# Attention scores from pairs of fp16 parts, two weight chunks rounded on GpSimd, context loaded in halves, and a residual entered by transposes

### What does this kernel compute?

```python
x = layernorm(x + attn(x, W_q, W_kv, W_o))        # B=2, S=256, D=256, 16 heads of 16; FFT, cumulated sum, inverse FFT
x = layernorm(x + xattn(x, ctx_2048, ...))        # 16 heads of 128, 4 KV heads
x = layernorm(x + ffn(x, w_gate, w_up, w_down))

def xattn(x, ctx, wq, wk, wv, wo, wk_ctx, wv_ctx, q_norm_w, k_norm_w):
    q, k, v = x @ wq, x @ wk, x @ wv
    q, k = rms_norm(q, q_norm_w), rms_norm(k, k_norm_w)
    k_ctx, v_ctx = rms_norm(ctx @ wk_ctx, k_norm_w), ctx @ wv_ctx      # 512 context rows
    q, k = rope(q), rope(k)
    scores = q @ concat(k_ctx, k).T / sqrt(128) + causal_mask
    return softmax(scores) @ concat(v_ctx, v) @ wo

def ffn(x, w_gate, w_up, w_down):                  # MX blocks of 32: weights to 4 bits, activations to 6 bits
    return mx_linear(silu(mx_linear(x, w_gate)) * mx_linear(x, w_up), w_down)
```

### What was edited?

Keys of the context, keys of the sequence and queries are kept as fp16 pairs. The high part comes from ScalarE (for the sequence's keys in a new job, k_seq_high); the low part is a subtraction, on VectorE for context keys and queries (k_low, q_low) and on GpSimd for the sequence's keys (k_seq_low). A scores product becomes three fp16 products. Banks of context keys are free only after k_low. Keys carry a factor of 16, which k_root takes out.

Chunks 4 and 5 of the FFN weights are rounded otherwise: ScalarE writes magnitudes of the whole chunk to SBUF in bf16 (pool_abs), VectorE applies the floor in place (mx_floor), and GpSimd does the addition and the rounding (pool_add, pool_round). VectorE still clips.

The context and its key weights are loaded and split in halves. The 4 products that put x into the sum of the first attention are marked as transposes. The load order and the four job lists are new; among others, combine_out stands ahead of the second projection, silu ahead of the first down_turn, q_turn 1 ahead of the first value products, high 0 ahead of the squares, and wv is loaded before wo and the last FFN chunk.

```diff
-    "ident", "rope_q", "ctx_t", "wk_ctx", "idft", "w_ot", "cum", "wv_ctx", "mask", "ffn0", "ffn3", "ffn1", "fold", "wq", "rope_k", "ffn2", "wk", "ffn4", "ffn5", "wv", "wo",
+    "ctx_t1", "rope_q", "ident", "ctx_t0", "idft", "wk_ctx0", "w_ot", "mask", "wk_ctx1", "cum", "wv_ctx", "ffn0", "ffn3", "ffn1", "ffn2", "wq", "wk", "rope_k", "ffn4", "wv", "fold", "wo", "ffn5",
...
+                elif what == "k_seq_low":
+                    pool.wait_ge(S["k_seq_high"], i + 1)
+                    g = slice(2 * i, 2 * i + 2)
+                    pool.tensor_tensor(k_seq_pair[:, 1, g], k_seq_t[:, g], k_seq_pair[:, 0, g], ALU.subtract).then_inc(S["k_seq_low"], 1)
...
+                elif what == "pool_add":
+                    pool.wait_ge(S["mx_floored"], i - BY_DVE + 1)
+                    pool.tensor_tensor(ffn[:, i], mx_mag[:, i - BY_DVE], ffn[:, i], ALU.subtract)\
+                        .then_inc(S["pool_added"], 1)
+                elif what == "pool_round":
+                    pool.wait_ge(S["pool_added"], i - BY_DVE + 1)
+                    pool.wait_ge(S["mx_back_done"], i - 1)
+                    pool.tensor_tensor(mx_q[:, i % 2], mx_mag[:, i - BY_DVE], ffn[:, i], ALU.subtract).then_inc(S["pool_rounded"], 1)
...
-                    act.activation(k_ctx_t[:, i], ps[:, k_bank[i]], ACT.Copy, scale=wk_scale).then_inc(S["k_ctx_out"], 1)
+                    act.wait_ge(S["wk_scaled"], 2)
+                    act.activation(k_ctx_t[:, 0, i], ps[:, k_bank[i]], ACT.Copy, scale=wk_scale).then_inc(S["k_ctx_out"], 1)
...
-                    act.wait_ge(S["split_low"], 1)
-                    act.copy(q_t[:, i * W:(i + 1) * W], ps[:, 4 + i]).then_inc(S["q_t_out"], 1)
+                    act.wait_ge(S["split_low_wk_ctx"], KD)
+                    act.copy(q_pair[:, 0, i * W:(i + 1) * W], ps[:, 4 + i]).then_inc(S["q_t_out"], 1)
+                elif what == "k_seq_high":
+                    act.wait_ge(S["k_seq_out"], i + 1)
+
+                    act.wait_ge(S["k_seq_done"], 2)
+                    g = slice(2 * i, 2 * i + 2)
+                    act.copy(k_seq_pair[:, 0, g], k_seq_t[:, g]).then_inc(S["k_seq_high"], 1)
+                elif what == "pool_abs":
+                    act.wait_ge(S["mx_unit_done"], i + 1)
+                    cut = ffn[:, i].bitcast(BF16).rearrange("p (n h) -> p n h", h=2)[:, :, 1]
+                    act.activation(mx_mag[:, i - BY_DVE], cut, ACT.Abs, scale=ROUND).then_inc(S["pool_abs_done"], 1)
...
+                if what == "k_low":
+                    dve.wait_ge(S["k_ctx_out"], i + 1)
+                    dve.scalar_tensor_tensor(out=k_ctx_t[:, 1, i], in0=ps[:, k_bank[i]], scalar=wk_scale, in1=k_ctx_t[:, 0, i],
+                                             op0=ALU.mult, op1=ALU.subtract).then_inc(S["k_low"], 1)
+                elif what == "q_low":
+                    dve.wait_ge(S["q_t_out"], i + 1)
+                    cols = slice(i * W, (i + 1) * W)
+                    dve.tensor_tensor(q_pair[:, 1, cols], ps[:, 4 + i], q_pair[:, 0, cols], ALU.subtract).then_inc(S["q_low"], 1)
...
+                elif what == "mx_floor":
+                    dve.wait_ge(S["pool_abs_done"], i - BY_DVE + 1)
+                    dve.tensor_scalar(mx_mag[:, i - BY_DVE], mx_mag[:, i - BY_DVE], 1.5 * ROUND, None, ALU.max).then_inc(S["mx_floored"], 1)
...
-                        pe.matmul(ps[:, 2 + i, k * P:(k + 1) * P], xt[:, k, i * P:(i + 1) * P], ident, start=(k == 0), stop=False)
+                        pe.matmul(ps[:, 2 + i, k * P:(k + 1) * P], xt[:, k, i * P:(i + 1) * P], ident, start=(k == 0), stop=False, is_transpose=True)
...
-                    last = pe.matmul(scores, keys, q_t[:, g * GW:(g + 1) * GW], start=True, stop=(kt != CT))
+                    for x, y in ((0, 0), (0, 1), (1, 0)):
+                        last = pe.matmul(scores, keys[:, x], q_pair[:, y, g * GW:(g + 1) * GW], start=(x == y), stop=(x == 1 and kt != CT))
```

More of the change, by code:

```diff
@@ L33 @@
 CHUNKS = 6
+BY_DVE = 4
 CW = 1024
@@ L38 @@
 WSCALE = 256.0
+KSCALE = 16.0
 ROUND = 2.0 ** 22
@@ L52 @@
 PE_ORDER = [
[L53 to L64, removed]
@@ new lines @@
+    ("spec_turn", 1), ("v_ctx", 0), ("v_ctx", 1), ("attn_out", 1), ("k_sums", 0), ("v_ctx", 2), ("x1_turn", 0), ("v_ctx", 3), ("x1_turn", 1),
+    ("q_project", 0), ("k_select", 0), ("k_seq", 0), ("q_project", 1), ("k_seq", 1), ("q_turn", 0), ("v_seq", 0), ("k_sums", 1), ("scores", 0),
+    ("scores", 1), ("k_select", 1), ("v_seq", 1), ("q_turn", 1), ("products", 0), ("scores", 2), ("scores", 3), ("scores", 4), ("products", 1),
+    ("scores", 5), ("scores", 6), ("products", 2), ("products", 3), ("products", 4), ("scores", 7), ("scores", 8), ("scores", 9), ("products", 5),
@@ new lines @@
+    ("scores", 10), ("scores", 11), ("products", 6), ("products", 7), ("products", 8), ("products", 9), ("scores", 12), ("o_turn", 0), ("scores", 13),
+    ("scores", 14), ("products", 10), ("scores", 15), ("products", 11), ("scores", 16), ("products", 12), ("products", 13), ("scores", 17),
+    ("products", 14), ("scores", 18), ("heads", 0), ("products", 15), ("scores", 19), ("products", 16), ("o_turn", 1), ("scores", 20), ("scores", 21),
+    ("products", 17), ("products", 18), ("scores", 22), ("products", 19), ("heads", 1), ("scores", 23), ("products", 20), ("products", 21),
@@ L67 @@
+    ("o_turn", 2), ("products", 22), ("products", 23), ("products_b", 18), ("heads", 2), ("o_turn", 3), ("products_b", 19), ("products_b", 20),
+    ("products_b", 21), ("products_b", 22), ("products_b", 23), ("heads", 3), ("o_turn", 4), ("fold", 0), ("heads", 4), ("warm", 1), ("down_turn", 0),
+    ("xq", 0), ("gate", 0), ("residual", 0), ("warm", 3), ("down_turn", 1), ("iq", 0), ("iq", 1), ("iq", 2), ("down", 0), ("iq", 3), ("down", 1),
+    ("down", 2), ("down", 3),
 ]
 ACT_ORDER = [
-    ("features", 0), ("square", 0), ("square", 1), ("high", 0), ("root", 0), ("features", 1), ("root", 1), ("high", 1), ("square", 2), ("m_out", 0),
@@ L70 @@
[L70 to L77, removed]
@@ L78 @@
-    ("silu", 0), ("root_table", 1), ("down_turn", 1), ("iq", 0), ("iq", 1), ("iq", 2), ("iq", 3), ("ln_root", 3),
+    ("features", 0), ("high", 0), ("square", 0), ("square", 1), ("k_scale", 0), ("root", 0), ("root", 1), ("high", 1), ("features", 1), ("high", 2),
+    ("m_out", 0), ("square", 2), ("high", 3), ("square", 3), ("root", 2), ("root", 3), ("high", 4), ("k_ctx", 0), ("k_ctx", 1), ("spec_turn", 0),
+    ("k_ctx", 2), ("spec_turn", 1), ("k_ctx", 3), ("v_ctx", 0), ("v_ctx", 1), ("ln_root", 0), ("ln_root", 1), ("x1_turn", 0), ("x1_turn", 1),
@@ L79 @@
+    ("exp", 14), ("mx_abs", 6), ("exp", 15), ("pool_abs", 4), ("exp", 16), ("exp", 17), ("exp", 18), ("pool_abs", 5), ("exp", 19), ("exp", 20),
+    ("o_turn", 1), ("mx_abs", 7), ("exp", 21), ("exp", 22), ("exp", 23), ("o_turn", 2), ("root_table", 2), ("o_turn", 3), ("o_turn", 4),
+    ("ln_root", 2), ("silu_table", 0), ("xq", 1), ("silu", 0), ("down_turn", 0), ("root_table", 1), ("down_turn", 1), ("iq", 0), ("iq", 1), ("iq", 2),
+    ("iq", 3), ("ln_root", 3),
 ]
 DVE_ORDER = [
-    ("tables", 0), ("norm_sum", 0), ("norm_sum", 1), ("unit", 0), ("unit", 1), ("low", 1), ("norm_sum", 2), ("norm_sum", 3), ("unit", 2), ("unit", 3),
@@ L82 @@
[L82 to L85, removed]
@@ new lines @@
+    ("norm_sum", 3), ("unit", 2), ("unit", 3), ("product", 0), ("low", 4), ("k_low", 0), ("product", 1), ("k_low", 1), ("k_low", 2), ("mx_scale", 0),
+    ("k_low", 3), ("stats", 0), ("stats", 1), ("scale", 0), ("scale", 1), ("mx_scale", 1), ("mx_add", 0), ("mx_round", 0), ("q_rope", 0),
+    ("mx_add", 1), ("q_scale", 0), ("k_turn", 0), ("mx_round", 1), ("q_rope", 1), ("q_low", 0), ("q_scale", 1), ("mx_add", 2), ("k_inv", 0),
+    ("mx_clip", 0), ("k_inv", 1), ("mx_round", 2), ("mx_scale", 2), ("k_turn", 1), ("mx_add", 3), ("q_low", 1), ("mx_round", 3), ("drain", 0),
@@ L185, in decoder_layer @@
         q_eps, k_eps, ln_eps, idle = small[:, 125:126], small[:, 126:127], small[:, 121:122], small[:, 212:216]
-        wk_scale = small[:, 210:211]
+        wk_scale, wk_plain = small[:, 210:211], small[:, 211:212]
         unseen, other_bias = small[:, 216:217], small[:, 218:219]
@@ L209, in decoder_layer @@
             "gated_up iq_turned down_done down_turned "
[L211 to L216, removed]
+            "feat_out wk_scaled split_high_ctx_t split_high_wk_ctx split_high_wv_ctx squared m_out_ready norm_root spec_turn_out k_ctx_out v_ctx_out ln_root x1_t_out q_squared k_plain_done v_seq_out q_root "
+            "k_sum_out k_root k_seq_high q_t_out exp_done o_t_out mx_abs_done pool_abs_done xq_out silu_done iq_out down_out "
+            "warm_ready split_low_wk_ctx split_low_wv_ctx norm_sum norm_inv unit_done product_step product_done ln_step ln_stats ln_inv normed "
+            "k_low q_low const_step bias_step bias_ready tables_ready q_cos_done q_sin_done q_inv q_added q_scaled k_sin_done k_seq_out "
```

(55 more changed lines are left out.)

73 lines of the change are left out of this document (42 added, 31 removed).

### Where does the old version spend its time?

One profiled execution on the slowest core, in us unless ns is written; L12 is line 12 of the kernel. 1 busy time (PEld: TensorE's weight loads), 2 busy tenths in 40 slices (PEclk: granted clock), 3 DMA queues, 4 the chain that ended last, 5 costly groups with the idle time before them and its releaser, 6 DMA issues.

```text
span 90.0 us, 1734 instructions; the slowest of 8 cores (88.6 to 90.0 us)
## 1 busy us (share of the span) xinstructions
PE 81.8 (91%) x591; PEld 59.1 (66%) x591; DVE 65.6 (73%) x157; ACT 55.0 (61%) x124; POOL 30.9 (34%) x27
## 2 busy tenths in 40 slices
PE   5999669999999999996999999999999989979930
PEld 5997647945474342873448899999869647849520
DVE  0000769799589849999998989987698683899741
ACT  0600585827876576677599679578665253986720
POOL 2000054000039600855058009998294008007000
PEclk9999999999999999999999999999999999999996
DMA  0969999999999999984100000000000000000001
GB/s 5 260 152 296 343 306 308 261 360 296 299 290 290 370 368 320 310 302 198 58 7 0 0 0 0 7 0 0 0 0 0 0 7 0 0 0 0 7 0 29
DMA packets 3895, 12.26 MB, mean 136 GB/s; under 512 B 688, under 2 KB 1328, under 8 KB 3632
## 3 DMA queue, kind: packets, MB, share of 16 engines
q1 hardware_dynamic: 3456, 11.83, 41.4%
q10 hardware_dynamic: 432, 0.33, 1.9%
HBM read 12.09 MB, written 0.07 MB: 135 GB/s over the span
## 4 chain that ended last, share of the span: by engine, by line
PE 38%; DMA 29%; SPq 15%; DVE 9%; ACT 5%; issue 2%
DMA wv<-in_wv 29%; PE ps L872 13%; PE ps L852 11%; SPq L268 10%; SPq L278 5%; PE ps L900 3%; PE ps L813 2%; PE ps L903 2%; ACT L430 1%; PE ps L880 1%; PE ps L958 1%; DVE small L492 1%; ACT w_t L439 1%; DVE small L479 1%; PE ps L943 1%
## 5 line engine op out<-in xcount | busy, mean ns | idle before, releaser
L319 POOL TENSOR_TENSOR ffn<-ffn,mx_blocks 128x1024 f32<-128x1024 f32 x6 | 11.5, 1914 | 17.3 <-DVE mx_blocks L635 17.2
L326 POOL TENSOR_TENSOR mx_s<-mx_q,mx_blocks 128x1024 bf16<-128x1024 bf16 x6 | 11.5, 1914 | 17.2 <-DVE mx_q L652 17.2
L430 ACT ACTIVATE probs<-ps,small 128x256 f32<-128x256 f32 x24 | 12.6, 566 | 5.2 <-PE ps L852 4.6
L872 PE MATMUL ps<-values,probs 128*128 128x129 f32 x96 | 13.1, 278 | 0.1
L872 PEld LDWEIGHTS ps<-values,probs 128*128 128x128 f32 x96 | 12.1, 191 | 1.6 <-ACT probs L430 0.7
L715 PE MATMUL ps<-warm 128*128 128x128 bf16 x146 | 11.2, 250 | 1.1 <-DVE warm L467 1.1
L715 PEld LDWEIGHTS ps<-warm 128*128 128x128 bf16 x146 | 10.7, 115 | 1.9 <-DVE warm L467 1.1
L640 DVE SCALAR_TENSOR_TENSOR ffn<-ps,ffn 128x512 f32<-128x512 f32 x12 | 8.1, 677 | 1.9 <-ACT ps L459 1.9
L852 PE MATMUL ps<-wk_ctx,k_ctx_t 128*128 128x256 f32 x32 | 8.7, 385 | 0.0
L630 DVE TENSOR_REDUCE mx_blocks<-ffn 128x32 f32<-128x1024 f32 x6 | 7.1, 1211 | 2.2 <-DMA ffn<-in_ffn 2.2
L648 DVE SCALAR_TENSOR_TENSOR mx_q<-ps,ffn 128x512 bf16<-128x512 f32 x12 | 8.2, 681 | 0.2
(11 more groups left out here) (154 smaller groups left out, 157.3 us busy)
## 6 DMA issues: line engine op xcount, KB each, us to landing
ffn<-in_ffn SPq DMA_DIRECT2D x6, 512.0 KB, 18.3
wq<-in_wq SPq DMA_DIRECT2D x1, 2048.0 KB, 20.8
wo<-in_wo SPq DMA_DIRECT2D x1, 2048.0 KB, 29.4
ctx_t<-in_ctx_t SPq DMA_DIRECT2D x1, 512.0 KB, 8.6
wk_ctx<-in_wk_ctx SPq DMA_DIRECT2D x1, 512.0 KB, 9.9
wv_ctx<-in_wv_ctx SPq DMA_DIRECT2D x1, 512.0 KB, 9.5
wk<-in_wk SPq DMA_DIRECT2D x1, 512.0 KB, 22.2
wv<-in_wv SPq DMA_DIRECT2D x1, 512.0 KB, 26.0
```

Source lines behind the costliest of these rows:

```text
L319: pool.tensor_tensor(by_block(ffn[:, i]), by_block(ffn[:, i]), per_block(mx_blocks[:, 1, i]), ALU.mult)\
L326: pool.tensor_tensor(by_block(mx_s[:, i % 2]), by_block(mx_q[:, i % 2]), per_block(mx_blocks[:, 2, i]), ALU.mult)\
L430: act.activation(probs[:, i], ps[:, SBANKS[i % 3], 0:GW], ACT.Exp, bias=other_bias if kt == KT - 1 else shift, scale=k_rms[:, kt * NKV + g ...
L872: last = pe.matmul(ps[:, o_bank(g, r), r * VW:(r + 1) * VW], probs[:, i, r * P:(r + 1) * P], values[:, kt, g], start=(i % KT == 0 and r == ...
```

### What were the times without the change?

| what | value |
| --- | --- |
| time, median of 3 runs | 93.11 us (92.37 to 93.85) |
| the profiled execution, its own time | 92.18 us |
| its span on the slowest core (core 2) | 90.0 us (all cores 88.6 to 90.0) |
| TensorE busy | 81.8 us (91%) |
| VectorE busy | 65.6 us (73%) |
| ScalarE busy | 55.0 us (61%) |
| GpSimd busy | 30.9 us (34%) |
| granted TensorE clock, mean of the core | 0.991 |

### What did the forecast say?

TensorE was taken to bound attention, the stage aimed at; gains of 4.0 us at best less 0.8 us for a later first exponential left 3.2 us: 93.1 - 3.2 = 89.9 us, between 88.2 and 91.8.

### What happened to the run time?

Slower: a run takes 4.9% more time than it did.

The kernel after took 97.68 us (median of 4, 97.13 to 97.90), the kernel before 93.34 us in the same comparison (median of 4): a ratio of 1.049, 95% interval 1.039 to 1.059. The profiled execution after took 97.13 us; its spans are 92.1 to 95.3 us by core.

What follows compares the result with a forecast made beforehand.

Steps and rivals of the forecast that it cites:

- GpSimd has room for four more operations, so I count neither.: GpSimd takes four more operations of about 2 us; neither this nor the rounding leaving VectorE was counted in the sum.
- Scores: Attention on TensorE: three 16-bit products take 0.33 us instead of 0.43, so 24 units give back 2.4 to 2.6 us.
- The loss expected for a later first exponential: Entry of attention: VectorE's added k_low and q_low jobs and second queries' earlier rope cost 0.8 us.
- does not bind: Rounding that leaves VectorE (8 x 0.68 us) frees it later, in a stage it does not bind; counted as nothing.
- wv's landing: Entry of attention: wv is loaded one 512 KB chunk earlier, a gain bounded at 0.7 us by TensorE's idle time.
- The residual's four records: Residual on TensorE: eight records become four, worth about 0.5 us in a stage without TensorE idle time.
- The silu: ScalarE: the silu no longer stands behind a 1.0 us copy, worth 0.3 us.
- The strongest rival that was named: Attention: TensorE stands for keys and queries, early VectorE jobs delay it 3 to 4 us, 93.5 us; within 2%: 0.15.

### Why was the prediction wrong?

**The outcome and its main cause.** The forecast was 89.9 us and a gain of 3.4%; the kernel took 97.68 us against 93.34 us, a ratio of 1.049. The main cause is that some VectorE operations don't run beside a GpSimd operation that began before them, but stand until it ends: in these traces the `tensor_scalar` operations from SBUF to SBUF on 4 columns or more and those with two inputs in SBUF, over 400 cases without an exception. The change gave GpSimd 12 us more work (30.9 to 43.0 us), and one piece of it, the rounding of FFN chunk 5, lay under the quantisation of x, the serial chain between the second attention and the FFN. There a VectorE operation on 128x4 numbers took 2.06 instead of 0.17 us. From the statistics of the layernorm behind the second attention to the first product with the gate weights it took 6.02 instead of 3.92 us, and from there to the last layernorm's statistics 8.31 instead of 6.93 us: 3.5 us of the 4.3 us lost. Giving that one rounding to VectorE, which lengthened VectorE's work by 1.22 us, brought these stretches to 4.14 and 7.18 us and took 2.9 us off the time on one chip (97.87 to 95.01 us; both kernels also had the context keys' reciprocal earlier, which by itself brought no gain in the time; ratios to the kernel before 1.058 and 1.026). The reverse was shown too: the kernel before with two useless GpSimd operations at that place took 97.06 instead of 93.27 us.

The Trainium skill states this in "SBUF — State Buffer", section "Who interferes with whom": a `tensor_scalar` of VectorE can enter a mode that takes the ports it shares with GpSimd. The same section of the Trainium skill states that a VectorE instruction with two SBUF inputs contends with a GpSimd instruction that reads SBUF, and that "Whoever issues first gets the shared pair for the whole instruction". The rows agree: held were 128x4 with one SBUF input (2.06 us) and 64x512 with two (1.64 instead of 0.69 us), not the operations that read PSUM (0.35 us), the `tensor_reduce` (0.29 us), the reciprocals (0.16 us) or the transposes (1.23 us) that ran beside GpSimd; and where a VectorE scaling with two SBUF inputs began first, it took its usual 0.69 us and the GpSimd product was the longer one (1.60 instead of 1.27 us).

**"GpSimd has room for four more operations, so I count neither."** This is the step that failed. GpSimd was busy for 34% of the span, so its own queue did have room; but its time isn't free, as VectorE, on whose chain the tail runs, stood with such operations until GpSimd was done. The term was put at nothing and was 2.1 us in the quantisation alone. The room that had to be looked at was the time of GpSimd in which VectorE has none of these operations to do. The kernel before already showed it: a clip of VectorE (128x1024 bf16, 0.42 us by itself) took 1.52 us at 39.19 us of its trace, during a GpSimd product, and a 128x16 step of the second quantisation 0.45 instead of 0.17 us at 82.32 us. The count was short as well: the four operations took 8.8 us, about as priced (4 x 2 us), but the low parts of the sequence's keys put two more on GpSimd, 2.5 us together, which were in no term.

**The clock was not in the sum.** In the hold TensorE ran out of work and stood for 2.5 us ahead of the gate products, on the profiled core from 80.1 to 82.6 us. Of the six cores that were at full clock until then, four fell to half clock behind this gap and two did not. On the profiled core the granted clock was 0.52 in the window from 84 to 86 us, the lower of its two levels (1.2 GHz), and the eight gate products took 1.92 us instead of 1.05. On two others the eight took 1.6 us, and on core 3 the fall came behind them and met the 40 filler products that follow (3.68 instead of 2.41 us). Either way the second transposition of the down weights, which waits behind both in TensorE's list, began 5.2 to 5.5 us behind the first gate product, against 3.4 us before and 3.9 us on the two cores at full clock; ScalarE's 1.0 us copy for it comes ahead of the last stage's small copies in its list. From the first gate product to the last statistics these four cores took 8.5 to 8.8 us and the two others 7.2. With the rounding on VectorE TensorE stood for 0.6 us, all cores kept full clock and the stretch was 7.18 us. So the half clock cost 1.3 to 1.6 us where it came. The 0.25 us left against the kernel before (6.93 us) was there at full clock too; the new list puts the residual's products ahead of the fillers and that transposition, but no run parts this from the rest.

**Scores: the size was right, the gain didn't arrive.** A unit's scores fell from 0.43 to 0.33 us on TensorE, as forecast. From the turned x1, the transposed output of the first layernorm, to the last exponential it still took 39.24 us instead of 37.72. The loss expected for a later first exponential was 0.8 us; it was 2.9 us, less 0.6 us gained ahead of it. Attention itself, from the first to the last exponential, became 1.4 us shorter, not 2.5. The claim that VectorE "does not bind" later failed with it: in the kernel after, VectorE was busy for 9.67 of the 10 us from 60 to 70 us, and its clips and floors, of a size that takes 0.42 us alone, took 1.81, 0.92, 1.91 and 0.85 us there and just before, behind GpSimd (the floors, two new operations of VectorE, were in no term). At the entry, the rope of the first keys took 2.36 instead of 1.40 us and the scaling of the second queries 1.54 instead of 0.69 us. Those holds sum to 5.6 us (0.96 + 0.85 + 1.39 + 0.50 + 1.49 + 0.43 us). ScalarE takes the magnitudes and the exponentials in one fixed list, so a late rounding holds up exponentials. With most of GpSimd's work left out (its large operations cut to an eighth of their columns, so that the output is no longer the layer's), and with chunk 5's rounding on VectorE and the first jobs of two lists as before, x1 to the last exponential took 35.89 us, 1.8 us less than before the change, and the kernel 90.33 us (ratio 0.972). So the gain of the fp16 scores is there to be had when GpSimd is nearly empty, and GpSimd's occupation stood in front of it; how much of those 1.8 us the kernel before would have gained by the same cut is open. Against the same kernel with GpSimd's full work the stretch fell by 3.4 us (39.25 to 35.89), 1.9 us of it ahead of the first exponential; how much of that is VectorE's holds and how much others' waits for GpSimd's results wasn't parted. The order alone is no cause: with the context keys' reciprocal 1.6 us earlier the first exponential came 1.6 us earlier and the last no earlier.

**Small terms.** wv's landing left the chain, as forecast. The residual's four records take 0.44 us instead of 0.99, as forecast. The silu brought 0.1 us, not 0.3: first gate product to gate's VectorE part is 1.3 us where the clock is full, 1.4 before.

**A cost that the prediction didn't look at.** TensorE now computes the product with w_ot ahead of the second projection. On core 5 it stood 3.2 us for that transfer and ran near half clock (0.63 and 0.52) from 14 to 18 us; it reached the turned x1 at 33.1 us where the slowest core before did at 31.4. Core 0 stood 2.2 us and got there at 32.1. Other cores were up to 1.3 us ahead of the median core before (29.7 against 31.0 us). The metric is the slowest core. With that order and ScalarE's as before, and chunk 5's rounding on VectorE, the ratio was 1.012 (1.006 to 1.017) and the cores of the profiled execution lay within 1.1 us of each other at x1. The old order doesn't rule a late core out: with it, in the kernel before with two useless GpSimd operations, one core stood 1.7 us for another input, ran at half clock from 16 to 18 us and reached x1 at 32.8 us; and in nine of thirteen executions of the kernel before on one chip a core was 1.6 to 2.5 us behind the median core. What this part is worth in time is open.

**The strongest rival that was named**, VectorE's early jobs delaying attention by 3 to 4 us, was near in size to what happened at the entry (+2.9 us). But 1.9 us of that went away with GpSimd's operations cut short and VectorE's jobs unchanged, and it was priced as the whole loss at 93.5 us; the tail wasn't in it.

### What carries over to other kernels?

GpSimd's idle share is no budget for work taken off VectorE. Before giving it an operation, look at which VectorE operations run in the same microseconds, of what kind they are and where their operands lie. In these traces those that read PSUM, reductions, reciprocals and transposes ran beside GpSimd at their usual length; `tensor_scalar` steps from SBUF to SBUF, down to 4 columns (not those on one), and operations with two inputs in SBUF stood for the rest of the GpSimd operation. Keep GpSimd empty over the serial chains, even if VectorE then does more, and look in the profile for tiny operations with long durations, since the profile books a hold as busy time (2.06 us for 4 columns) and not as a wait.

### What did the runs show of the hardware that was not expected?

- A small held VectorE operation ends with the GpSimd operation, whatever its own size: 128x4 took 2.06, 1.11 and 2.04 us. A `tensor_scalar` on one column (128x1) isn't held at all: 0.14 to 0.15 us beside GpSimd in 50 cases, as alone. Large ones add most of their own time to it: the 64x512 product that began 0.5 us into a 1.6 us GpSimd product ended 0.5 us behind it (0.69 us alone).
- A hold can cost twice: TensorE, idle for 2.5 us meanwhile, then fell to half clock on four of six cores, and with the two useless GpSimd operations (3.1 us idle) on all eight. These two operations added 2.8 us up to the gate products and 1.2 us behind them.
- It works the other way round too: a GpSimd product of 1.27 us took 1.60 us where a VectorE scaling with two SBUF inputs had begun 0.2 us before it.
- The landing of one 256 KB weight in the early rush of transfers differed between cores of one execution by 2.6 us (w_ot at 12.1 to 14.7 us).
